# Moving the transposes of gathered edge rows ahead of the first layer in a graph network's main loop

**Profiler page.** The page is one execution under the profiler, slowest core; times in us unless marked ns, Lnnn a source line. Parts: engine busy times, 40 slices in busy tenths (PEclk is TensorE's granted clock), DMA queues, the critical chain, the costliest instruction groups (busy, mean ns, idle before and its releaser), DMA issues. The chain is left out here.

```text
span 2914.3 us, 54614 instructions
## 1 busy us (share of the span) xinstructions
PE 2835.6 (97%) x18457; PEld 2571.9 (88%) x18457; DVE 2282.0 (78%) x4001; ACT 1958.3 (67%) x2992; POOL 1820.8 (62%) x1732
## 2 busy tenths in 40 slices
PE   5999999999999999999999999999999989999996
PEld 4999999999999999999999999999999979988885
DVE  5787777778787878777777878787877769999996
ACT  3676766767676767676676767676767646666554
POOL 5665656656565656565655656565656547777776
PEclk9999999999999999999999999999999989999998
DMA  4444544444454544454544445444445457766664
GB/s 137 150 156 149 166 144 166 156 147 160 144 169 149 164 148 156 150 166 143 166 152 151 159 144 169 149 164 147 157 150 166 137 169 245 250 244 242 236 239 148
DMA packets 253121, 488.25 MB, mean 168 GB/s; under 512 B 37615, under 2 KB 165206, under 8 KB 253090
## 3 DMA queue, kind: packets, MB, share of 16 engines
q1 hardware_dynamic: 202498, 387.58, 39.6%
q0 software_dynamic: 50176, 99.91, 10.6%
q10 hardware_dynamic: 416, 0.40, 0.0%
HBM read 284.67 MB, written 206.22 MB: 168 GB/s over the span
## 5 line engine op out<-in xcount | busy, mean ns | idle before, releaser
L486 ACT ACTIVATE pair<-pair,bias 128x512 f32<-128x512 f32 x784 | 513.8, 660 | 670.9 <-PE pair L858 656.1
L391 POOL TENSOR_TENSOR xb<-xn,b_row 128x1024 f32<-128x1024 f32 x196 | 469.8, 2397 | 548.2 <-DVE y L669 548.1
L647 DVE TENSOR_TENSOR h_lo<-pair,h_hi 128x1024 fp32r<-128x1024 f32 x392 | 476.8, 1216 | 280.0 <-ACT h_hi L488 279.2
L869 PE MATMUL pair<-w_hi,h_hi 128*128 128x256 f32 x1960 | 562.9, 287 | 4.8 <-DVE h_lo L647 3.1
L869 PE MATMUL pair<-w_lo,h_hi 128*128 128x256 f32 x1960 | 555.0, 283 | 0.0
L869 PE MATMUL pair<-w_hi,h_lo 128*128 128x256 f32 x1960 | 555.0, 283 | 0.0
L345 POOL DMA_INDIRECT xe<-in_x_dram,e_stage x392 | 405.9, 1036 | 176.5 <-issue 97.7
L499 ACT ACTIVATE o<-y,nb,rs 128x256 f32<-128x256 f32 x784 | 407.6, 595 | 3.5 <-DVE nb L700 3.5
L488 ACT CAST h_hi<-pair 128x1024 fp32r<-128x1024 f32 x392 | 398.0, 1015 | 12.5
L858 PE MATMUL pair<-xt_hi,w_hi 128*128 128x512 f32 x980 | 400.6, 409 | 4.1 <-DVE run L721 2.1
L858 PE MATMUL pair<-xt_lo,w_hi 128*128 128x512 f32 x980 | 384.5, 392 | 0.0
(11 more groups left out here) (124 smaller groups left out, 6192.9 us busy)
## 6 DMA issues: line engine op xcount, KB each, us to landing
xn<-in_x_dram SPq DMA_DIRECT2D x196, 512.0 KB, 4.1
out_dram<-o SPq DMA_DIRECT2D x196, 512.0 KB, 3.0
seg<-seg_tab SPq DMA_DIRECT2D x74, 512.0 KB, 5.1
xdb_tab<-xdb SPq DMA_DIRECT2D x49, 512.0 KB, 4.9
h_tab<-src_h SPq DMA_DIRECT2D x49, 512.0 KB
h_tab<-dst_h SPq DMA_DIRECT2D x49, 512.0 KB, 6.2
xn<-h_tab SPq DMA_DIRECT2D x49, 512.0 KB, 5.1
xb<-xdb_tab SPq DMA_DIRECT2D x49, 512.0 KB, 4.0
```

The source lines that it names most:

```text
L391: nc.gpsimd.tensor_tensor(xb[:, b], xn[:, u], b3_row[:, :].unsqueeze(1).to_broadcast([P, S, D]), ALU.add).then_inc(xb_ok, 1)
L486: nc.scalar.activation(ps[:, k], ps[:, k], ACT.Relu, bias=bias[:, n, k:k + 1]).then_inc(hf_ok[n], 1)
L647: nc.vector.tensor_tensor(h_lo[:, h], ps[:, :, :], h_hi[:, h].bitcast(f32), ALU.subtract).then_inc(hlo_ok[n], 1)
L869: ins = nc.tensor.matmul(ps[:, s // 2, s % 2 * D:(s % 2 + 1) * D], a[:, k, s * P:(s + 1) * P], wx[:, w, k], start=first, stop=end)
```

**Old kernel.**

| | before |
|---|---|
| device time, median of 3 (lowest to highest) | 2921.07 us (2920.2 to 2923.01) |
| the profiled execution's own time; its span | 2916.1 us; 2914.3 us |
| TensorE matmul busy, whole span | 2835.6 us (97%) |
| VectorE busy | 2282.0 us (78%) |
| ScalarE busy | 1958.3 us (67%) |
| GpSimd busy | 1820.8 us (62%) |
| TensorE busy, 100 to 2200 us of the span | 2100.00 of 2100.00 us |
| granted TensorE clock in that stretch | 1.00 |

**Reference program.**

```python
def _sage_conv(x, src, dst, W_l, b_l, W_r):
    msgs = x[src]
    agg = jax.ops.segment_sum(msgs, dst, num_segments=N_NODES)
    deg = jax.ops.segment_sum(jnp.ones((src.shape[0],), x.dtype), dst, num_segments=N_NODES)
    mean = agg / jnp.maximum(deg, 1.0)[:, None]
    return mean @ W_l + b_l + x @ W_r
...
h = jax.nn.relu(_sage_conv(x, src, dst, W1_l, b1, W1_r))
h = jax.nn.relu(_sage_conv(h, src, dst, W2_l, b2, W2_r))
return h @ W3 + b3
...
x = _layernorm(x + _L0_gnn_ref(x, edge_index, ...), axis=-1)
```

**Modification.** TensorE's order within a tile is changed. The wait for `y_ok` now stands ahead of the first layer at every u. At u = 0 and u = 1 the edge transposes follow the transposes of x at once, and the first layer comes behind them; at u = 2 and u = 3 the edge products stay behind the first layer. No instruction is added or left out, and the order on ScalarE, VectorE and GpSimd is as before.

```diff
@@ -955,12 +955,15 @@
                     if not (last and u >= 2):
                         pe.wait_ge(hlo_ok[0], g + 1)
                         turn_rows(i + (u + 2) // U, (u + 2) % U, pair[u])
+                    after(pe, y_ok, g - 1)
+                    if u < 2:
+                        edges(i, u, pair[u + 2])
                     if not (last and u == 3):
                         pe.wait_ge(xlo_ok, g + 2)
                         edges_left(i, u)
                         first_layer((u + 1) % 2, pair[(u + 1) % 4])
-                    after(pe, y_ok, g - 1)
-                    edges(i, u, pair[(u + 2) % 4])
+                    if u >= 2:
+                        edges(i, u, pair[u - 2])
                     if not (first and u == 0):
                         third_layer(g - 1, pair[(u + 3) % 4])
                     pe.wait_ge(hlo_ok[0], g + 1)
```

**Outcome.** The kernel now needs 2.7% more time.

| | before | after |
|---|---|---|
| device time, median (lowest to highest), 5 runs each | 2921.07 us (2918.68 to 2927.29) | 3000.80 us (2996.83 to 3003.73) |
| span of the profiled execution | 2914.3 us | 2995.0 us |
| TensorE busy, 100 to 2200 us | 2100.00 us | 2049.95 us |
| granted TensorE clock in that stretch | 1.00 | 1.00 |

The ratio is 1.0267, with a 95% interval of 1.0250 to 1.0285: 2.7% slower.

What follows compares the result with a forecast made beforehand. TensorE was taken to bound the main loop; 1.4 + 0.2 - 0.16, about 1.45 us per pass, over 48 or 49 passes made 70 us: 2991 us, 2.4% slower, 8 times in 10 within 2968 to 3008.

Steps and rivals of the forecast that it cites:

- The wait at u = 1: Ahead of the edge transposes at u = 1, TensorE waits 1.35 us for VectorE's residual addition, 1.4 with the handover.
- The wait at u = 2: Ahead of the first layer at u = 2, TensorE waits 0.1 to 0.3 us for VectorE's residual addition.
- The gain from joined transposes: On TensorE, joining two blocks at u = 0 and u = 1 saves about 0.16 us a pass, 8 us in 49.
- The way to the other side: VectorE's chain shortens as edge rows lie ready earlier; residual in time, only joined transposes remain: 2913 us; chance of faster 0.05.

**Why the prediction was nearly right, and where it was not.**

**The main cause of the measured outcome** is a wait of TensorE, busy without a gap before, for VectorE: 1.40 us in each of 47 recorded passes, in front of the edge transposes of u = 1. They write the PSUM tile that VectorE's residual addition still reads. Shortening VectorE's two scans at u = 0 by 1.06 us, by leaving out half of their columns, with TensorE's work in the changed order, cut that wait to 0.33 us and the time from 3000.8 to 2945.6 us. Giving ScalarE and VectorE the edge work in the order in which TensorE now makes it, with the scans' table loaded a pass ahead, removed the wait, and the kernel took 2917.3 us, 0.998 of before.

**The wait at u = 1: right.** The prediction said that VectorE would reach the residual's end later than TensorE reaches the edge transposes, by 1.35 us, with the handover 1.4. In the changed kernel VectorE's chain (the low part of the first layer's result, that of the edge rows, the two scans, the residual) ended 7.77 us after the first layer of u = 0, TensorE was at the edge transposes after 6.43 us, and the tile became 1.41 us longer. Both causes it named were seen apart: with u = 1 alone moved the blocks stood 0.52 us further apart than the transposes take, as the first layer no longer filled that gap; the remaining 0.88 came only when u = 0 was moved too and its first layer started later.

**The wait at u = 2: right in kind, its subtraction a little high.** The prediction said 0.1 to 0.3 us, as the wait for the residual now stands ahead of the first layer; the tile became 0.21 us longer, 0.19 of it by the weight loads. The subtraction it names gives 0.33 with the rows of the kernel before (6.75 us of VectorE's chain less 6.42), just above its range. In the changed kernel the chain took only 6.57 us: before, VectorE came to its head, the low part of the first layer's result, without idle time, and now it waited there 1.25 us for ScalarE, so the earlier work no longer held it up. With that wait put back behind the first layer a pass took 48.77 us and not 49.00, and TensorE's other wait stayed as it was.

**The gain from joined transposes: the step that failed.** The first product behind a block of transposes takes 0.08 us longer than the next, and the prediction took this for a price of changing from transposes to products, which joining two blocks would save twice per pass, 0.16 us, 8 us in all. Nothing was saved: the 0.08 us came back between the two blocks, 0.87 us from the start of one to the start of the next, at u = 0, where the trace shows no wait. In the run that shortened the scans the two waits between the blocks were taken away too, and the 0.87 us remained, so the waits are not its cause; it came at the end of a block whether a product or another block followed. And in the kernel in which all engines follow the new order and TensorE never waits, with both pairs of blocks joined, a pass took 47.39 us; 47.37 before less 0.16 would have been 47.21. Hence the pass of the changed kernel got 1.61 us longer and not 1.45, and the kernel took 3000.8 us and not 2991.

**The way to the other side did not come.** The prediction's way to a faster kernel was that the edge rows lie ready earlier and VectorE's chain shortens. They did lie ready earlier, but ScalarE and VectorE take their work in the order of their programs, and those still had the first layer's results ahead of the edge rows. VectorE's chain took 7.77 us as before, and only started later, behind an idle time of 1.87 us where it had been 0.97.

**What the prediction had not seen:** the wait for the residual was only the first place at which the late chain was met. With the edge transposes moved at u = 0 alone, TensorE never waits for the residual, and yet the kernel took 2964.1 us: 0.28 us per pass went to the first layer of u = 1, which waits for the scans, and 0.47 us to the third layer, which waits for a low part further down VectorE's list.

The Trainium skill, in Perfetto Trace Analysis, Optimization Strategy, says that the same gap repeating on the engine that should be saturated can mean that there isn't enough SBUF or PSUM for the next tile. The trace agrees in part: the gap of 1.40 us came 47 times and was a wait for a PSUM tile; but it went away without any more PSUM, by the order of the engines that empty it and a table loaded a pass earlier.

**What to carry to other kernels.**

A block of work moved earlier on the engine that bounds pushes back all that stood behind it; follow the result of what is pushed back through the in-order list of the next engine, and see which buffer that engine frees last. If producers are put in another order, let the engines that consume take the same order, and look whether their loads are early enough for it: here, with the order alone, the gap only moved. Before moving work to merge blocks for the price of a switch, look whether that price is paid at the end of each block, whatever follows.

**What the runs showed that was not expected.**

A block of eight float32 transposes took 0.79 to 0.80 us up to the start of the product behind it, 0.10 us each, where no wait stood in front of it. At its end 0.08 us more were lost, whether a product or another block of transposes came next, and between two blocks with and without a wait instruction there. What in the block's end costs this was not settled.

VectorE was busy for 76% of the span, and looked to have room. The view of busy time by stretch of the changed kernel shows where it had none (stretch; PE, PEld, DVE, ACT and POOL busy us and instructions; clock, DMA share, GB/s):

```profile
1030.00:1036.00 6.00, 4.84 (x30) 4.02 (x29) 5.86 (x12) 3.55 (x5) 2.81 (x3) 1.00 0.25 92
```

In the six us around the wait VectorE worked 5.86, TensorE 4.84. The Trainium skill, in Perfetto Trace Analysis, Identifying the Most-Contended Engine, calls an engine's share of busy time, for VectorE among others, a fair measure of how close it is to its roofline. In this trace that share is 98% in the stretch and 76% over the span, which averages it with tiles in which VectorE idles, above all u = 3, where it is busy for 8.06 of 14.99 us.
